# Inverse transform along H: every other group of eight channels in even and odd halves on array quadrants

## The diff under test

The 96 channels are done in 12 groups of eight. Groups 0, 2, 4, ... are split: the H frequencies are sorted into even and odd halves (`HF`, applied to both DFT matrices along H), each half gives 64 output rows from 64 frequencies, and each channel needs four products of 64x64 by 64 columns, one on each quadrant. ScalarE copies the odd half and two single rows out of PSUM, and VectorE forms sums and differences into `V`. Groups 1, 3, 5, ... keep one product per channel. A group now takes two banks, and VectorE copies one bank less. The edge sums of the layers are cut in two pieces where they were one.

```diff
-N_C = CB // 4
+C_CH = 8
+N_C = CB // C_CH
+C_PAIRS = N_C // 2
+C_TAKEN = (C_PAIRS + 1, C_PAIRS - 1)
+HF = np.array(list(range(0, H, 2)) + list(range(1, H, 2)))
-T_BANKS = (0, 1, 2, 7, 3, 4, 5)
+T_BANKS = (0, 1, 2, 3, 7, 4, 5)
-C_BANKS = (6, 3, 4, 5)
+C_BANKS = ((6, 7), (4, 5), (0, 1), (2, 3))
-    m["dft_h"] = np.vstack([c_h, s_h])
-    m["idft_h"] = np.hstack([cos(np.outer(n, k65)), sin(np.outer(n, k63))])
+    m["dft_h"] = np.vstack([c_h, s_h])[:, HF]
+    m["idft_h"] = np.hstack([cos(np.outer(n, k65)), sin(np.outer(n, k63))])[HF]
+    even, odds = HF[:HALF], HF[HALF:]
+    m["idft_h_halves"] = np.vstack([np.hstack([cos(np.outer(even, n[0:33])), sin(np.outer(even, n[1:32]))]),
+                                    np.hstack([cos(np.outer(odds, n[0:32])), sin(np.outer(odds, n[1:33]))])])
+        def c_banks(j):
+            return [bank[:, b, :] for b in C_BANKS[j % 4]]
+        def c_halves(i):
+            return [b.rearrange("p (c h) -> p h c", h=HALF) for b in c_banks(2 * i)]
-        def take_c(copy, j, e):
-            copy(V[:, :, 4 * j:4 * j + 4],
-                 c_bank(j).rearrange("p (c h) -> p h c", h=P)).then_inc(c_taken[e], 1)
+        def take_c(copy, i, half, e):
+            at = C_CH * (2 * i + 1) + 4 * half
+            copy(V[:, :, at:at + 4], c_banks(2 * i + 1)[half].rearrange("p (c h) -> p h c", h=P)).then_inc(c_taken[e], 1)
 # TensorE, inverse
-                    for i in range(4):
-                        last = mm(c_bank(j)[:, i * P:(i + 1) * P], ZT[:, 4 * j + i, :], mat["idft_h"],
-                                  start=True, stop=True)
-                    last.then_inc(c_done, 1)
+                    i = j // 2
+                    if j % 2 == 0:
+                        if j >= 4:
+                            pe.wait_ge(c_joined, u * C_PAIRS + (i - 1))
+                        pe.nop(nofuse=True)
+                        for c in range(C_CH):
+                            for half in range(2):
+                                cols = slice(half * HALF, (half + 1) * HALF)
+                                for r in range(2):
+                                    last = mm(c_halves(i)[r][cols, :, c], ZT[r * HALF:(r + 1) * HALF, C_CH * j + c, cols],
+                                              mat["idft_h_halves"][r * HALF:(r + 1) * HALF], start=True, stop=True)
+                        last.then_inc(c_halves_done, 1)
+                        continue
+                    for half in range(2):
+                        if j >= 4:
+                            pe.wait_ge(c_taken[half], u * C_TAKEN[half] + (i - 1))
+                        for c in range(4):
+                            last = mm(c_banks(j)[half][:, c * P:(c + 1) * P], ZT[:, C_CH * j + 4 * half + c, :], mat["idft_h"],
+                                      start=True, stop=True)
+                        last.then_inc(c_done, 1)
+                pe.wait_ge(c_joined, (u + 1) * C_PAIRS)
 # ScalarE
+                for i in range(C_PAIRS):
+                    act.wait_ge(c_halves_done, u * C_PAIRS + (i + 1))
+                    (even, odds), v, q = c_halves(i), V[:, :, C_CH * 2 * i:C_CH * (2 * i + 1)], HALF // 2
+                    copy(v[:, q, :], even[:, q, :])
+                    copy(v[:, HALF + q, :], odds[:, HALF - 1, :])
+                    copy(odd_h[i % 2], odds).then_inc(c_kept, 1)
+                    for half in range(2 if i + 1 == C_PAIRS else 1):
+                        act.wait_ge(c_done, u * N_C + (2 * i + half + 1))
+                        take_c(copy, i, half, 0)
 # VectorE
-                    last = dve.scalar_tensor_tensor(v[:, :, 1:P], e[:, :, 1:P][:, :, ::-1], f, v[:, :, 1:P],
-                                                    ALU.mult, ALU.add)
+                    for cols in (slice(1, HALF), slice(HALF, P)):
+                        last = dve.scalar_tensor_tensor(v[:, :, cols], e[:, :, cols][:, :, ::-1], f, v[:, :, cols],
+                                                        ALU.mult, ALU.add)
+                for i in range(C_PAIRS):
+                    dve.wait_ge(c_kept, u * C_PAIRS + (i + 1))
+                    even, odds, v, q = c_halves(i)[0], odd_h[i % 2], V[:, :, C_CH * 2 * i:C_CH * (2 * i + 1)], HALF // 2
+                    dve.tensor_tensor(v[:, 0:q, :], even[:, 0:q, :], odds[:, 0:q, :], ALU.add)
+                    dve.tensor_tensor(v[:, q + 1:HALF + 1, :][:, ::-1, :], even[:, 0:q, :], odds[:, 0:q, :], ALU.subtract)
+                    dve.tensor_tensor(v[:, HALF + 1:HALF + q, :], even[:, q + 1:, :], odds[:, q:HALF - 1, :], ALU.add)
+                    dve.tensor_tensor(v[:, HALF + q + 1:, :][:, ::-1, :], odds[:, q:HALF - 1, :], even[:, q + 1:, :],
+                                      ALU.subtract).then_inc(c_joined, 1)
+                    if i + 1 < C_PAIRS:
+                        dve.wait_ge(c_done, u * N_C + (2 * i + 2))
+                        take_c(dve.tensor_copy, i, 1, 1)
```

More of the change, by code:

```diff
@@ L29 @@
 PAR_COLS, HPAR_COLS = 9, 5
-CONST_SHAPES = [("dft_w", P), ("dft_h", P), ("idft_h", P), ("idft_w_sum", P), ("idft_w_diff", P), ("identity", P),
+CONST_SHAPES = [("dft_w", P), ("dft_h", P), ("idft_h", P), ("idft_h_halves", HALF), ("idft_w_sum", P), ("idft_w_diff", P), ("identity", P),
                 ("edge_a", CB), ("edge_lower", CB), ("edge_upper", CB), ("sign", W_COLS), ("hartley_gain", 2 * CB),
@@ L119, in t_place @@
     return q - (q > T_EDGE)
-C_BANKS = (6, 3, 4, 5)
-C_BEHIND = [max([T_EDGE + 1] + [q for q in range(N_TT) if q != T_EDGE and T_BANKS[t_place(q) % len(T_BANKS)] == b])
+C_BANKS = ((6, 7), (4, 5), (0, 1), (2, 3))
+C_BEHIND = [max([T_EDGE + 1] + [q for q in range(N_TT) if q != T_EDGE and T_BANKS[t_place(q) % len(T_BANKS)] in b])
             for b in C_BANKS]
@@ L219, in spectral_layers @@
         O1 = [O1t[:, i * 12 * P:(i + 1) * 12 * P].rearrange("p (t n) -> p t n", n=4 * P) for i in range(2)]
+        odd_h = [O1t[:, i * C_CH * HALF:(i + 1) * C_CH * HALF].rearrange("p (h c) -> p h c", c=C_CH) for i in range(2)]
         ring_own = sb("ring_own", [P, 4 * 8 * CB])
@@ L257, in spectral_layers @@
         t_done, t_taken = sem("t_done"), [sem("t_taken_act"), sem("t_taken_dve")]
+        c_halves_done, c_kept, c_joined = sem("c_halves_done"), sem("c_kept"), sem("c_joined")
         c_done, c_taken = sem("c_done"), [sem("c_taken_act"), sem("c_taken_dve")]
@@ L275, in t_bank @@
             return bank[:, 6 if q == T_EDGE else T_BANKS[t_place(q) % len(T_BANKS)], :]
-        def c_bank(j):
-            return bank[:, C_BANKS[j % 4], :]
+        def c_banks(j):
+            return [bank[:, b, :] for b in C_BANKS[j % 4]]
+        def c_halves(i):
+            return [b.rearrange("p (c h) -> p h c", h=HALF) for b in c_banks(2 * i)]
         def d_banks(k):
@@ L711, in inverse @@
                 for j in range(N_C):
-                    needed = {**dict(enumerate(C_BEHIND)), (P - CB) // 4: N_TT - 1}.get(j)
-                    if needed is not None:
+                    if j < 5:
                         for e in range(2):
-                            pe.wait_ge(t_taken[e], u * t_copies(N_TT - 1, e) + t_copies(needed, e))
-                    if j >= 4:
-                        pe.wait_ge(c_taken[j % 2], u * (N_C // 2) + ((j - 4) // 2 + 1))
-                    for i in range(4):
-                        last = mm(c_bank(j)[:, i * P:(i + 1) * P], ZT[:, 4 * j + i, :], mat["idft_h"],
-                                  start=True, stop=True)
-                    last.then_inc(c_done, 1)
+                            pe.wait_ge(t_taken[e], u * t_copies(N_TT - 1, e) + t_copies((C_BEHIND + [N_TT - 1])[j], e))
+                    i = j // 2
[19 more added lines that the diff above has]
+                pe.wait_ge(c_joined, (u + 1) * C_PAIRS)
                 for e in range(2):
-                    pe.wait_ge(c_taken[e], (u + 1) * (N_C // 2))
+                    pe.wait_ge(c_taken[e], (u + 1) * C_TAKEN[e])
             def rows(u, chunks):
@@ L814, in _ @@
                         take_turn(copy, q, 0)
-                for j in range(0, N_C, 2):
-                    act.wait_ge(c_done, u * N_C + (j + 1))
-                    take_c(copy, j, 0)
+                for i in range(C_PAIRS):
[7 more added lines that the diff above has]
+                        take_c(copy, i, half, 0)
                 odd_rows(u, range(NCHUNK - 1 if u + 1 == n_unit else TAIL[0]))
@@ L937, in _ @@
                         take_turn(dve.tensor_copy, q, 1)
-                for j in range(1, N_C, 2):
-                    dve.wait_ge(c_done, u * N_C + (j + 1))
-                    take_c(dve.tensor_copy, j, 1)
+                for i in range(C_PAIRS):
[9 more added lines that the diff above has]
+                        take_c(dve.tensor_copy, i, 1, 1)
                 join_rows(u, range(NCHUNK if u + 1 == n_unit else TAIL[0]))
```

## What the kernel has to compute

```python
def layer(x, w1, b1, w2, b2):                    # layers 0 to 2; 0 has norm='ortho'
    f = rfft2(x, axes=(1, 2)).reshape(B, H, W // 2 + 1, 8, 96)
    o1r = relu(ein(f.real, w1[0]) - ein(f.imag, w1[1]) + b1[0])
    o1i = relu(ein(f.imag, w1[0]) + ein(f.real, w1[1]) + b1[1])
    o2r = ein(o1r, w2[0]) - ein(o1i, w2[1]) + b2[0]
    o2i = ein(o1i, w2[0]) + ein(o1r, w2[1]) + b2[1]
    return irfft2(softshrink(o2r, .01) + 1j * softshrink(o2i, .01), s=(H, W)) + x

def last_layer(x, w1, b1, w2, b2):
    f = fft2(x, axes=(1, 2), norm='ortho')
    Xh = (f.real - f.imag)[:, :, :W // 2 + 1].reshape(B, H, W // 2 + 1, 8, 96)
    o = softshrink(ein(relu(ein(Xh, w1[0]) + b1[0]), w2[0]) + b2[0], .01)
    return ifft2(o, s=(H, W), axes=(1, 2), norm='ortho').real + x
```

## Baseline

| what | before |
|---|---|
| median of 3 runs | 5197.15 us |
| the profiled execution's own time | 5199.2 us |
| its span | 5197.4 us |
| TensorE matmuls busy | 5101.5 us (98%), x45296 |
| VectorE busy | 3298.6 us (63%) |
| ScalarE busy | 1878.9 us (36%) |
| GpSimd busy | 2748.3 us (53%) |
| chain that ended last | TensorE 93%, VectorE 5% |
| of it the inverse along H (L720) | 7% |

### One profiled run, no edit

One profiled execution on the slowest core, in us unless ns is written; L12 is line 12 of the kernel. 1 busy time (PEld: TensorE's weight loads), 2 busy tenths in 40 slices (PEclk: granted clock), 3 DMA queues, 4 the chain that ended last, 5 costly groups with the idle time before them and its releaser, 6 DMA issues.

```text
span 5197.4 us, 110048 instructions
## 1 busy us (share of the span) xinstructions
PE 5101.5 (98%) x45296; PEld 3113.3 (60%) x45296; DVE 3298.6 (63%) x5917; ACT 1878.9 (36%) x3633; POOL 2748.3 (53%) x2228
## 2 busy tenths in 40 slices
PE   6999999999999999999999999999999999999999
PEld 4575565755657466574665746647566475664755
DVE  5675756756567565675666666566675656756566
ACT  2252332524325243252432424324243342433424
POOL 3826628266282753817538174481844818358163
PEclk9999999999999999999999999999999999999999
DMA  4022140221402214022140311403123140231203
GB/s 111 14 68 57 26 104 15 71 54 26 108 11 71 54 26 108 11 71 54 26 108 14 80 41 38 96 18 90 27 52 82 25 96 15 64 70 26 56 5 74
DMA packets 583289, 281.14 MB, mean 54 GB/s; under 512 B 551440, under 2 KB 557584, under 8 KB 582800
## 3 DMA queue, kind: packets, MB, share of 16 engines
q1 hardware_dynamic: 582800, 274.09, 22.9%
HBM read 122.23 MB, written 100.66 MB: 43 GB/s over the span
## 4 chain that ended last, share of the span: by engine, by line
PE 93%; DVE 5%; issue 1%; ACT 1%; DMA 0%; SPq 0%; POOL 0%; DVEq 0%; POOLq 0%
PE bank L525 59%; PE bank L499 7%; PE bank L720 7%; PE bank L516 5%; PE bank L734 3%; PE bank L736 3%; PE bank L646 3%; PE bank L709 3%; PE bank L519 2%; DVE S L827 2%; PE bank L652 2%; DVE S L829 1%; ACT O L781 0%; DMA T<-x 0%; DVE S L304 0%
## 5 line engine op out<-in xcount | busy, mean ns | idle before, releaser
L525 PE MATMUL bank<-S,M 64*64 64x512 f32 (+2 forms) x15552 | 1808.4, 549 | 25.5 <-ACT O L781 25.2
L525 PE MATMUL bank<-O,M 64*64 64x512 f32 (+2 forms) x15552 | 1813.5, 549 | 0.0
L456 POOL TENSOR_SCALAR S<-S,prm 128x1024 f32<-128x1024 f32 (+5 forms) x912 | 1735.3, 1910 | 0.0
L781 ACT ACTIVATE O<-bank,prm 128x512 f32<-128x512 f32 (+2 forms) x1296 | 790.7, 646 | 2219.1 <-PE bank L525 2197.3
L827 DVE SCALAR_TENSOR_TENSOR S<-bank,prm,S 128x512 f32<-128x512 f32 (+2 forms) x1152 | 832.9, 723 | 1160.0 <-PE bank L525 1160.0
L525 PEld LDWEIGHTS bank<-S,M 64*64 64x64 f32 x15552 | 811.5, 132 | 862.6 <-issue 845.2
L525 PEld LDWEIGHTS bank<-O,M 64*64 64x64 f32 x15552 | 810.8, 132 | 728.0 <-issue 693.6
L829 DVE SCALAR_TENSOR_TENSOR S<-bank,prm,S 128x512 f32<-128x512 f32 (+2 forms) x1152 | 839.6, 729 | 40.6
L449 POOL TENSOR_TENSOR mark<-const 1x1 f32<-1x1 f32 x432 | 88.1, 204 | 1181.6 <-PE bank L525 1180.9
L424 POOL TENSOR_TENSOR w_in<-w_in,const 128x768 f32<-128x768 f32 x16 | 23.5, 1468 | 1058.9 <-DMA par_in<-par 1058.9
L753 ACT ACTIVATE T<-bank 65x260 f32<-65x260 f32 (+2 forms) x1216 | 399.6, 394 | 232.1 <-DVE T L921 147.3
(11 more groups left out here) (70 smaller groups left out, 4543.1 us busy)
## 6 DMA issues: line engine op xcount, KB each, us to landing
T<-x SPq DMA_DIRECT2D x64, 768.0 KB, 8.6
T<-x SPq DMA_DIRECT2D x32, 1536.0 KB, 14.5
out<-ring_own SPq DMA_DIRECT2D x256, 192.0 KB, 3.2
out<-O SPq DMA_DIRECT2D x240, 192.0 KB, 3.2
ring_own<-S SPq DMA_DIRECT2D x336, 128.0 KB, 2.4
w_in<-w SPq DMA_DIRECT2D x48, 384.0 KB, 3.1
ring_own<-S SPq DMA_DIRECT2D x48, 80.0 KB, 2.1
ring_own<-S SPq DMA_DIRECT2D x48, 64.0 KB, 2.0
```

Source lines behind the costliest of these rows:

```text
L456: last = pool.tensor_scalar(v, v, q[:, col:col + 1], None, ALU.add)
L525: return mm(o[c * NB:(c + 1) * NB], m[r * NB:(r + 1) * NB, col:col + NB], v[r * NB:(r + 1) * NB], start=start, stop=stop)
L781: act.activation(O1[s % 2][0:rows, t, 0:n], mix_bank(t)[0:rows, 0:n], ACT.Relu, bias=bias).then_inc(o1_ready, 1)
```

## On the chip

The kernel now needs 0.93% less time.

The kernel after takes 5150.15 us (median of 5 runs, 5147.57 to 5151.3), the kernel before 5197.84 us beside it (5 runs); the ratio is 0.9907, with a 95% interval of 0.9894 to 0.9921. That is 47.7 us less.

The account below looks back on a forecast made before the run. The prediction took TensorE to bound the kernel in the inverse along H. Per unit 10.8 + 6.1 + 1.6 = 18.5 us, 3.1 us less, 50 us in all, gave 5150 us, range 5110 to 5215.

Parts of the forecast that it names:

- The sum: Inverse along H, per unit: TensorE's products, switches and last join take 18.5 us, 3.1 us less than before.
- 48 channels unsplit: Inverse along H: 48 of 96 channels keep their product, 96 instructions at 0.112 us each, 10.8 us per unit.
- 384 quadrant instructions: Inverse along H: the other 48 channels' products, paced by weight loads starting some 16 ns apart, take 6.1 us per unit.
- changes between the forms: Inverse along H: eleven switches between split and unsplit products, with their waits, cost 0.1 us each, 1.1 us per unit.
- longer end of the stage: End of the inverse along H: the last join behind the last product takes 0.5 us more than the copy before.
- VectorE stays hidden: Inverse along H: a pair of groups costs VectorE 2.3 us, ScalarE about 1.7, TensorE about 2.9, hiding the first two.
- The feared rival: Inverse along H: quadrant products don't overlap fully; at 35 ns each, 13.4 us, kernel about 5265 us; slower: chance 0.18.
- The edge sums: Hartley stage: splitting the edge sums adds some 0.2 us of VectorE, about 3 us in all.

## Looking back

### Why the prediction was right

**The main cause.** The kernel was bound by TensorE in the inverse along H, and the change shortened half of that work there. Eight channels took 1.79 us of TensorE unsplit and take 1.09 us as 64 instructions on four quadrants that work side by side. The stage, from its first product to the first product of the inverse along W, went from 22.31 to 19.18 us, and 3.13 us times 16 units is 50 us, against 47.7 us measured (5197.84 to 5150.15 us). Two runs show the cause. With all groups unsplit and the rest of the change kept, the kernel took 5202.03 us, no different from before by its interval (0.9997 to 1.0015). With the quadrant products put in an order where neighbours share a quadrant, a split group took 3.33 us and the kernel 5362.35 us (one run): splitting gains only through the four quadrants running at once.

**The sum was right, two of its terms were not.** The prediction counted 18.5 us of TensorE and tail per unit against 21.6, a gain of 3.1 us. Measured by the same terms it is 18.3 us; their errors nearly cancel, and that is luck.

| term, us per unit | predicted | measured |
|---|---|---|
| 48 channels unsplit | 10.8 | 6 x 1.79 = 10.7 |
| 384 quadrant instructions | 6.1 (16 ns each) | 6 x 0.93 = 5.6 (14.5 ns) |
| changes between the forms | 1.1 (11 of 0.1) | 6 x (0.16 + 0.19) = 2.1 |
| longer end of the stage | 0.5 | -0.1 |

The 16 ns came from four weight loads of the layers' products that began within some 50 ns, and it was close, in part by luck: in the trace these four begin 35, 6 and 7 ns apart, and the next four only 0.43 us after the first, so it is a mean within a burst and not a rate that those products keep up. The 0.1 us for a change of form had no row behind it and was too small by almost half. With split and unsplit groups in runs of two, six changes fewer per unit, the kernel took 5133.09 us, and the chain showed 0.93 and 1.79 us for the second group of a run against 1.09 and 1.98 us for the first. The page TensorEngine Tiling (Array Packing) of the Trainium skill, section Key Properties, says that changing the tiling mode drains TensorE; the 0.16 and 0.19 us agree with that, though no run here shows that it is a drain.

**The end of the stage.** It was put at 0.5 us longer, for the last join. It is a little shorter: from the end of TensorE's last product to the first of the next step 340.26 - 339.52 = 0.74 us after (the last 16 begin at 337.47 and are busy for 2.05), 343.33 - 342.47 = 0.86 before. The last split group is followed by 1.98 us of unsplit products, and most of ScalarE's copy and the four joins fit beside them.

**VectorE stays hidden, with more room than was thought.** The joins were put at 0.41 us each and took 0.40 to 0.42, and with a bank copy VectorE was forecast to work 2.3 us for every pair of groups. But neighbouring instructions overlap: four joins take 1.31 us from the start of the first to the start of the copy behind them (329.16 to 330.47), and of the 3.07 us of a pair of groups VectorE is busy for 1.99:

```profile
324.16:327.23 3.07, 3.07 (x84) 2.88 (x87) 1.99 (x6) 1.33 (x4) 0.00 (x0) 1.00 0.00 0
```

How many groups may be split was limited by something that the prediction didn't look at. With all twelve groups split the kernel took 5230.36 us, slower than before the change, and the stage 22.22 us in the first unit. There TensorE stood still for 7.3 us per stage in the middle of groups, each time until 1.2 to 1.6 us after a block of 256 of its instructions had landed, while ScalarE waited for its products. The joins of twelve groups would take about 12 x 1.31 = 15.7 us (an estimate from the pace above). So that run doesn't show that the joins forbid a full split. By these traces the unsplit groups help by using few instructions, 16 pairs of load and product in 1.79 us against 64 in 0.93; no run changed that alone.

**The feared rival.** It took the layers' quadrant products of 512 and 256 columns, drew a line through 126 and 84 ns each and read 42 ns at no columns, 35 ns at best. The measured cost is 14.5 ns. The step that failed is the reading of busy time as a pace. (1508.3/12096 is also 125 ns, not 126.) Products of the two 512-column rows lie over one another in parts of the layers: the rows add up to 3051 us, while one or the other runs during 2723 us. The timeline gives the pace. Rounds of four 512-column products start 0.43 us apart (200.28 and 200.71), 107 ns a product; three rounds of 256 columns load their weights in 0.61 us, a single round takes 0.18, so they start (0.61 - 0.18)/2 = 0.215 us apart, 54 ns a product:

```profile
115.37 0.61 PEld L525 LDWEIGHTS bank<-S,M 64*64 64x64 f32 x12 [0.25 <-issue]
```

Half the columns take half the time, so nothing near 42 ns is left at no columns. Between 64 and 32 columns the time no longer falls: with half the moving columns a split group took 1.06 us instead of 1.09.

**The edge sums.** They were put at 3 us. The stage saves 50.1 us and the kernel 47.7, and with all groups unsplit but the rest of the change kept the kernel was 3.2 us slower than before, with an interval that includes no difference (0.9997 to 1.0015). Both leave room for the 3 us; neither tells the edge sums from the rest of what was kept.

### What to carry to other kernels

Where TensorE is the bound and a product has a symmetry that halves both its sides, four 64x64 products side by side can cost half of one full product even at 64 columns: order them so that neighbours stand on different quadrants, and keep groups of one form together, since each change of form costs 0.16 to 0.19 us. Count what the split gives to the engines that empty PSUM, by the pace at which their instructions follow each other and not by the sum of their durations. Count TensorE's instructions too: four small products for one large one are four times as many, and here TensorE stood still 1.7 us at a time when it used up 127 pairs of load and product in 2.09 us, and not at all when they lasted 4.9 us. Such pauses can cost more than themselves: TensorE's clock fell behind them, and the work that followed paid too.

### What the hardware showed beyond that

- A weight load with its product on alternating quadrants costs 14.1 to 14.5 ns with 64x64 weights and 64 columns, the same spacing with 32 moving columns, and 13.2 ns with 32 stationary columns. Below that size there was hardly any time to win. The page TensorE: Matmul & The Clock Gate of the Trainium skill, section Back-to-back issue gap, gives an issue floor of about 25 ns between matmuls of 1 to 64 columns. Here, with four quadrants in turn, the measured spacing is below it, and the measurement decides.
- On one quadrant alone the same pair takes 52 ns.
- TensorE's instructions arrive in blocks of 16384 bytes, 256 instructions. With only small products in a row they arrived too slowly: in the stage of the first unit a block was used up in 2.09 us and the next came into use only 3.3 to 3.8 us after it.
- With all groups split the granted clock was 1.00 through the first unit's stage, where TensorE was busy for 9.45 of 16.59 us and then idle for 2.24, and fell to 0.67 and 0.56 in the 4.4 us behind it, at a cost of 28 us over the kernel. In the kernel after it stays 1.00, with 0.74 us idle there, and no kernel here but the one with all groups split has a lower clock before its last 8 us.
